# Two graph layers with top-2 experts: the setup of layer 1 and of the routers moved to the entry, and the expert slots' gathers held to TensorE's pace

## The chip, the cores and the metric

The kernel runs on one core of a Trainium2 chip (trn2). A core has TensorE for matmuls (PE in the rows; its weight loads are PEld), VectorE (DVE), ScalarE (ACT), GpSimd (POOL) and SyncE (SP). They run their own instruction streams and meet only at semaphores. SP and POOL issue the transfers here: SP the regular ones, POOL the indirect ones (gathers and scatters). The metric is the device time of one execution in microseconds, lower is better.

## The reference, cut to what matters

Two layers work on x of 128 graphs x 64 nodes x 256 features, that is 8192 tokens.

```python
# each layer
x = x + gnn(layernorm(x), adj, W, a)      # softmax over a graph's neighbours, then elu
x = x + ffn(layernorm(x), router, ...)    # the 2 best of 8 experts for each token
# layer 0's ffn: gelu experts 256 -> 256 -> 256, router_w is (8, 256), result added to its input
# layer 1's gnn: scores through a leaky relu; its ffn: relu experts 256 -> 512 -> 256, Wg is (256, 8), with biases bg and bias
```

## The kernel before, in words

Each layer has four stages: attention over the graphs, normalising the tokens and routing them, sorting the token-expert pairs into slots, and the experts' products slot by slot.

**Attention.** The 64 tiles of 128 tokens go in 8 groups of 8 tiles. For group g the instruction streams are written out by hand: PE turns x (`turn_x`), multiplies by W (`project`), forms the edge scores (`edges`, lines 778 and 779, into PSUM bank 4), turns the probabilities (`turn_probs`) and multiplies by them (`attend`). DVE does `soft`, `normalise_probs`, the additions to x and the statistics (`first_stats`, `first_norm`) two groups ahead. POOL makes the inverse root of the variances (`inverse_root`), the mask (`no_edges`), the diagonal that `edges` needs (`diagonal`, L583), and cuts expert weights into two half-precision parts. W is centred beforehand: PE sums its columns into bank 4 (`column_sums`), and DVE's `centre_weights` subtracts the mean and computes W times a. For layer 0 that happens at the entry. For layer 1 it happens in group 3 of layer 0, and the routers' preparation (two small transposes on PE, then `router_setup` on DVE) in group 5. In both, PE waits for DVE's signal `setup_dve` before it may write the next edge scores into bank 4.

**Loads.** SP issues in order: W and a of layer 0, the first two of 16 pieces of x, two pieces of the adjacency, W and a of layer 1, the other 14 pieces of x, the small vectors (b1 of both layers, both routers, the gate's two biases), and then adjacency and weights as they come free.

**Slots.** A slot is 256 token-expert pairs, mostly of one expert. Layer 0 has 68 slots (64 and 4 mixed ones), layer 1 two phases of 36. PE runs, for slot s: `output(s)` (L971), `turn_over(s + 3)` (L940, eight transposes of gathered rows), `hidden(s + 2)` (L957). In layer 0 PE's loop holds four slots.

POOL gathers the rows of each slot with two indirect transfers of 128 rows: in layer 0 from `split_tokens` (1 KB a row, L664) into a ring of four slots, in layer 1's phase one from `token_rows` (2056 bytes a row, L675) into a ring of eight. A gather waits until its place in the ring is free: in layer 0 until the slot four before it has been turned over (`T_mm`), in layer 1 until the row of the slot eight before it has been stored (`kept`). For slots 3 to 7 of both layers there is one more wait, `first_products`: on `h_mm`, which PE raises at the end of each `hidden`; slot s waits until `hidden(s - 3)` has ended. `at(n)` is n plus a constant that all such counters start from. In phase one of layer 1 POOL also issues eight early gathers for phase two (`fetch_early`), one after each of the slots 8 to 15.

Of the kernel before, what the change touches and what calls it, by code (L numbers as in the profile page):

```python
# [15 lines left out]
P = 128  # L16
GRAPHS = 128
NODES = 64
D = 256
KC = D // P  # L20
# [5 lines left out]
E = 8  # L26
# [4 lines left out]
ST = SLOT // P  # L31
# [4 lines left out]
RUN = [n + MIXED for n in BIG]  # L36
# [8 lines left out]
RING = 2 * SU  # L45
EARLY = 4
# [15 lines left out]
def at(n):  # L62

    return n + AHEAD


def build(nc, x_in, adj, W_gnn, a_gnn, router, gate_b, gate_bias, w1, b1, w2, b2, out):

    ctx = ExitStack()
    with ctx:  # L70
# [3 lines left out]
        def sem(name):  # L74
            return ctx.enter_context(nc.semaphore(name))
# [129 lines left out]
        const_ready = sem("const_ready")  # L205
        gnn_in = sem2("gnn_in")
        small_in = sem("small_in")
        b2_in = sem("b2_in")
        setup_dve = sem("setup_dve")
        setup_mm = sem("setup_mm")  # L210
# [149 lines left out]
        def rows_of():  # L360

            return token_rows.rearrange("(t p) c -> p t c", p=P)
# [25 lines left out]
        def _(sp):  # L388
# [27 lines left out]
            load_adj(0)  # L416
            load_adj(1)
            load_gnn(1)
            for c in range(2, TILES // 4):
                load_x(c)  # L420
            with nc.allow_non_contiguous_dma(reason="vectors onto partitions"):
                for L in range(2):
                    base = L * E * HID[0] // P
                    sp.dma_start(b1T[:, base:base + E * HID[L] // P].rearrange("p (e c) -> p e c", e=E),
                                 b1[L].rearrange("e (c p) -> p e c", p=P)).then_inc(small_in, 16)
            sp.dma_start(rt_rows[:], router[0]).then_inc(small_in, 16)
            sp.dma_start(rt_sb[:, KC * E:2 * KC * E].rearrange("p (k n) -> p k n", k=KC),
                         router[1].rearrange("(k p) n -> p k n", p=P)).then_inc(small_in, 16)
            for k, v in enumerate((gate_b, gate_bias)):
                sp.dma_start(gb_bc[:, k * E:(k + 1) * E],  # L430
                             v.rearrange("(one e) -> one e", one=1).to_broadcast([P, E])).then_inc(small_in, 16)
# [72 lines left out]
        def _(pool):  # L504
# [56 lines left out]
            for L in range(2):  # L561
# [89 lines left out]

                def first_products(L, s):

                    if 3 <= s < RING:
                        pool.wait_ge(h_mm[L], at(s - 2))

                def gather(t):
# [44 lines left out]
                if L == 0:  # L702
                    for t in range(STILES[0]):
                        if t == 0:
                            for t_ in range(AHEAD_G):
                                gather(t_)
                        if t + AHEAD_G < STILES[0]:
                            gather(t + AHEAD_G)
                else:
                    pool.wait_ge(x_stored, 16 * GROUPS)  # L710
                    pool.wait_ge(gates_stored, 16)
                    R = RUN[1]
                    for s in range(R):
                        fetch(s)
                        if s == RING:
                            pool.wait_ge(slots_ready[1], at(2))
                        if RING <= s < RING + ST * EARLY:
                            fetch_early(s - RING)
                    phase_written()
                    pool.wait_ge(slots_ready[1], at(3))  # L720
                    for s in range(R, R + EARLY):
                        if s > R:
                            pool.wait_ge(o_mm[1], at(s + 1))
                        fetch(s + EARLY)
                        fetch(s)
                    scatter(R)
                    for s in range(R + 1, 2 * R):
                        scatter(s)
                        if s + RING - 1 < 2 * R:
                            pool.wait_ge(T_mm[1], at(s + 5))  # L730
                            fetch(s + RING - 1)
# [3 lines left out]
        def _(pe):  # L735
# [8 lines left out]
                last.then_inc(setup_mm, 1)  # L744

            column_sums(0)

            def turn_x(L, n, q):

# [53 lines left out]
            for L in range(2):  # L803
# [10 lines left out]
                if L == 1:  # L814
                    turn_x(L, 0, 2)
                turn_x(L, 0, 3)
                project(L, 0, 2)
                project(L, 0, 3)
                edges(L, 0)
                for g in range(GROUPS):  # L820
                    n = g + 1
                    if n < GROUPS:
                        turn_x(L, n, 0)
                        turn_x(L, n, 1)
                        project(L, n, 0)
                        turn_x(L, n, 2)
                        project(L, n, 1)
                        turn_x(L, n, 3)
                    turn_probs(L, g)
                    if L == 0 and g == 3:  # L830
                        pe.wait_ge(sm_ready[L], at(g + 1))
                        column_sums(1)
                    if L == 0 and g == 5:
                        pe.wait_ge(small_in, 16 * 6)
                        pe.wait_ge(const_ready, 3)
                        pe.wait_ge(sm_ready[L], at(g + 1))
                        for c in range(KC):
                            last = nc.tensor.transpose(bank[4][:, c * E:(c + 1) * E], rt_rows[:, c * P:(c + 1) * P], ident[0:E, 0:E])
                        last.then_inc(setup_mm, 1)
                    if n < GROUPS:  # L840
                        project(L, n, 2)
                    attend(L, g, 0)
                    if n < GROUPS:
                        project(L, n, 3)
                    attend(L, g, 1)
                    attend(L, g, 2)
                    if L == 0 and g == 3:
                        pe.wait_ge(setup_dve, 2)
                    if L == 0 and g == 5:
                        pe.wait_ge(setup_dve, 3)  # L850
                    if n < GROUPS:
                        edges(L, n)
                    attend(L, g, 3)
# [141 lines left out]
        def _(act):  # L995
# [65 lines left out]
            for L in range(2):  # L1061
# [127 lines left out]
                if L == 1:  # L1189
                    act.wait_ge(gates_ready[1], at(1))  # L1190
                    with nc.allow_non_contiguous_dma(reason="two gates at the end of each token's row"):
                        act.dma_start(rows_of()[:, :, 2 * D:ROW], gates[:].rearrange("p (t k) -> p t k", k=TOPK)).then_inc(gates_stored, 16)
                act.wait_ge(slots_ready[L], at(1))
                first = of_slots(act, slot_expert, L, phase(0, L, 2), 1)
                for s in range(2):
# [5 lines left out]
        def _(dve):  # L1201
# [8 lines left out]

            def router_setup():

                dve.wait_ge(const_ready, 3)
                dve.wait_ge(setup_mm, 3)
                ch.mark(V.tensor_copy(rt_sb[:, 0:KC * E], bank[4][:, 0:KC * E]))
                ch.wait()
                ch.mark(ts(rt_sb[:], rt_sb[:], WSCALE, None, ALU.mult))
                ch.wait()
                rt3 = rt_sb[:].rearrange("p (c e) -> p c e", e=E)
                rt16_3 = rt16[:].rearrange("p (c e) -> p c e", e=2 * E)  # L1220
                ch.mark(V.tensor_copy(rt16_3[:, :, 0:E], rt3))
                ch.wait()
                tt(rt16_3[:, :, E:2 * E], rt3, rt16_3[:, :, 0:E], ALU.subtract).then_inc(setup_dve, 1)

            def centre_weights(L):

                dve.wait_ge(setup_mm, L + 1)
                for c in range(KC):
                    ch.mark(stt(wg(L, c, 0, D), bank[4][:, 0:D], -1.0 / D, wg(L, c, 0, D), ALU.mult, ALU.add))
                ch.wait()  # L1230
                for c in range(KC):
                    for j in range(2):
                        ch.mark(stt(junk, wg(L, c, 0, D), 1.0, a_rows[:, (2 * L + j) * D:(2 * L + j + 1) * D], ALU.mult, ALU.mult,
                                    accum_out=wg(L, c, D + j, 1)))
                        ch.wait()
                dve.sem_inc(setup_dve, 1)
# [130 lines left out]
            for L in range(2):  # L1367
# [5 lines left out]
                for g in range(2):  # L1373
                    for h in range(2):
                        if L == 1:
                            add_outputs(g, h)
                            if g == 0:
                                first_rstd(4 * h, 4)
                        else:
                            first_stats(L, g, h)  # L1380
                    if L == 0:
                        first_norm(L, g)
                for g in range(GROUPS):
                    ahead = g + 2 < GROUPS
                    soft(L, g)
# [11 lines left out]
                    if L == 0:  # L1397
# [7 lines left out]
                        add_exp(L, g, 1)  # L1405
                        if ahead:
                            first_norm(L, g + 2)
                        if g == 3:
                            centre_weights(1)
                        if g == 5:  # L1410
                            router_setup()
                        add_relu(L, g, 2)
                        add_exp(L, g, 2)
                    else:
# [59 lines left out]
                for a in range(2):  # L1474
                    ch.mark(stt(by_pair(lg, a), by_pair(bank[6 + a][:], 0), 1.0 / WSCALE, by_pair(lg2, a), ALU.mult, ALU.add))
                if L == 1:
                    ch.wait()
                    ch.mark(tt(te(lg), te(lg), rows(gb_bc[:, 0:E], TILES), ALU.add))
                    ch.wait()
                    ch.mark(tt(te(lg), te(lg), rows(gb_bc[:, E:2 * E], TILES), ALU.add))  # L1480
# [283 lines left out]
```

## Time and profile before

| what | value |
|---|---|
| runs, median of 3 | 1343.88 us (1340.86 to 1344.32) |
| the profiled execution | 1342.8 us |
| its span, first to last instruction | 1341.1 us |
| mean granted TensorE clock (1 is full) | 0.872 |
| PE busy | 1068.5 us (80%) |
| DVE busy | 955.8 us (71%) |
| POOL busy | 704.8 us (53%) |
| ACT busy | 550.7 us (41%) |

The trace is of the one profiled execution, so its stretches add up to its span and not to the median. Busy shares are averages over stages with different limits. Times in the rows are us from the span's start; a line number L is one of the kernel before. A row of the timeline gives start, duration, engine, line, operation, output and inputs, how many instructions were merged, and in brackets how long the engine stood idle before it and what ended that.

### The profile page before, as it was taken

How to read it: one execution, taken by the hardware profiler on the slowest of the kernel's cores; microseconds unless marked ns; L12 is line 12 of the kernel's file. 1: busy time of each engine (PE TensorE's matmuls, PEld its weight loads, DVE VectorE, ACT ScalarE, POOL GpSimd, SP SyncE). 2: the span in 40 equal slices, each digit the busy share in tenths (PEclk: the TensorE clock that was granted, in tenths of full speed). 3: DMA queues.
4: the chain of work that ended last, by engine and by line, in shares of the span. 5: the costliest groups of instructions: out<-in, count | busy, mean ns of one | idle time of the engine just before them, and what ended most of it. 6: DMA issues, size and time to landing. Idle time of an engine off the chain costs nothing. (4 is left out here: it accounts for less than half of the span.)

```text
span 1341.1 us, 31628 instructions
## 1 busy us (share of the span) xinstructions
PE 1068.5 (80%) x9392; PEld 893.9 (67%) x9393; DVE 955.8 (71%) x1855; ACT 550.7 (41%) x1229; POOL 704.8 (53%) x752
## 2 busy tenths in 40 slices
PE   6989758158999994568777387569999999899995
PEld 4767547147888884346556274359889988788984
DVE  3787778966777773569998797947767766566663
ACT  2655467732222221477777485212222232222221
POOL 3466667026666662778771182036533206677773
PEclk9999855559999998788889757679999999899998
DMA  8411125004555554335543453437766725444440
GB/s 271 84 48 33 43 92 188 1 27 151 170 162 168 160 165 126 95 103 164 158 135 101 126 185 129 34 95 230 229 186 184 179 81 147 120 137 138 138 142 20
DMA packets 126095, 172.53 MB, mean 129 GB/s; under 512 B 35109, under 2 KB 94000, under 8 KB 125744
## 3 DMA queue, kind: packets, MB, share of 16 engines
q0 software_dynamic: 28288, 83.03, 22.6%
q1 hardware_dynamic: 89504, 88.22, 20.5%
q10 hardware_dynamic: 8208, 0.07, 0.9%
q8 instruction: 53, 0.87, 0.3%
q14 instruction: 42, 0.34, 0.1%
HBM read 100.87 MB, written 71.44 MB: 128 GB/s over the span
## 5 line engine op out<-in xcount | busy, mean ns | idle before, releaser
L1180 ACT ACTIVATE arena<-bank,b1T 128x256 f32<-128x256 f32 (+1 forms) x464 | 175.9, 457 | 512.8 <-PE bank L957 512.8
L971 PE MATMUL bank<-WREG,arena 128*128 x2544 | 300.9, 273 | 15.2 <-issue 10.3
L957 PE MATMUL bank<-arena,WREG 128*128 128x256 f16 (+1 forms) x2784 | 310.9, 266 | 2.6 <-DVE arena L1679 2.5
L971 PEld LDWEIGHTS bank<-WREG,arena 128*128 128x128 f16 x2544 | 245.5, 98 | 51.5 <-issue 21.8
L957 PEld LDWEIGHTS bank<-arena,WREG 128*128 x2784 | 252.0, 99 | 31.8 <-issue 3.9
L1685 DVE CAST arena<-arena 128x1024 f16<-128x1024 f32 (+1 forms) x140 | 81.6, 583 | 190.9 <-ACT arena L1180 190.8
L664 POOL DMA_INDIRECT arena<-split_tokens,gather_row x136 | 134.9, 992 | 134.7 <-DVE gather_row L1668 58.4
L771 PE MATMUL bank<-wg_sb,arena 128*128 128x258 f32 x512 | 144.6, 432 | 44.0 <-ACT arena L1003 38.7
L593 POOL DMA_INDIRECT WREG<-expert_outputs,pos_both x128 | 127.1, 993 | 63.9 <-issue 36.8
L675 POOL DMA_INDIRECT X<-token_rows,gather_row x72 | 72.9, 1012 | 165.5 <-DVE scatter_row L1673 67.4
L771 PEld LDWEIGHTS bank<-wg_sb,arena 128*128 128x128 f32 x512 | 106.0, 216 | 67.8 <-ACT arena L1003 40.6
L1687 DVE TENSOR_TENSOR arena<-arena 128x1024 f16<-128x1024 f32 (+1 forms) x140 | 135.4, 967 | 4.8
L675 POOL DMA_INDIRECT X<-first_rows,gather_row x72 | 79.9, 1110 | 71.7 <-DMA first_rows<-X 49.0
L1679 DVE COPY arena<-bank 128x1024 f16<-128x1024 f16 x140 | 95.4, 683 | 27.2 <-PE bank L940 20.4
L1697 DVE SCALAR_TENSOR_TENSOR arena<-bank,b_bc 128x512 f32<-128x512 f32 (+1 forms) x152 | 96.6, 642 | 5.2 <-PE bank L971 5.2
L645 POOL TENSOR_TENSOR arena<-arena 128x512 f16<-128x512 f32 x64 | 75.4, 1187 | 46.3 <-DVE arena L1449 46.3
L692 POOL DMA_INDIRECT out<-X,scatter_row x72 | 79.7, 1107 | 37.0 <-issue 19.5
L859 PE MATMUL bank<-ident,arena 128*128 128x128 f16 x512 | 65.2, 307 | 37.1 <-POOL arena L645 36.0
L1014 ACT ACTIVATE arena<-bank,minus_one,cols 128x258 f32<-128x258 f32 x128 | 71.8, 566 | 39.2 <-PE bank L771 29.0
L1271 DVE SCALAR_TENSOR_TENSOR X<-WREG,cols,X 128x256 f32<-128x256 f32 x128 | 62.4, 546 | 32.7 <-DMA WREG<-expert_outputs,pos_both 32.1
L859 PEld LDWEIGHTS bank<-ident,arena 128*128 128x128 f16 x512 | 48.7, 138 | 42.3 <-POOL arena L645 39.1
L799 PE MATMUL bank<-arena 128*128 128x256 f32 x256 | 69.6, 406 | 8.4 <-DVE X L1352 5.6
(205 smaller groups left out, 1527.5 us busy)
## 6 DMA issues: line engine op xcount, KB each, us to landing
first_rows<-X SPq DMA_DIRECT2D x72, 257.0 KB, 4.2
expert_outputs<-arena SPq DMA_DIRECT2D x68, 256.0 KB
X<-in_x SPq DMA_DIRECT2D x16, 512.0 KB, 6.0
split_tokens<-arena SPq DMA_DIRECT2D x16, 512.0 KB, 2.9
stage_w<-in_L_ffn_W SPq DMA_DIRECT2D x16, 512.0 KB, 4.4
token_rows<-X SPq DMA_DIRECT2D x8, 1024.0 KB, 6.9
token_rows<-arena SPq DMA_DIRECT2D x16, 512.0 KB, 3.6
stage_w<-in_L_ffn_w SPq DMA_DIRECT2D x16, 256.0 KB, 2.7
```

Source lines behind the costliest of these rows:

```text
L593: nc.gpsimd.indirect_dma_start(out=ring0[:, o:o + D], out_offset=None, in_=yslots, in_offset=bass.IndirectOffsetOnAxis(ap=pos_i[k][:, t:t ...
L664: nc.gpsimd.indirect_dma_start(out=gat[:, u * 512:(u + 1) * 512], out_offset=None, in_=table, in_offset=bass.IndirectOffsetOnAxis(ap=gathe ...
L675: nc.gpsimd.indirect_dma_start(out=token_row(ST * j + a, 0, ROW), out_offset=None, in_=first_rows if f else token_rows, in_offset=bass.Ind ...
L771: last = mm(Wh_bank(t), xT[:, b:b + P], wg(L, c, 0, WA), start=c == 0, stop=c == KC - 1)
L859: last = nc.tensor.transpose(bank[q % 2][:, j * (P // 2):(j + 1) * (P // 2)].bitcast(F16), y16[:, (8 * q + j) * P:(8 * q + j + 1) * P], id ...
L957: last = mm(hb, w1_at(L, ea, wh, kc, fc), tT[:, tb:tb + width], start=n == 0, stop=n == 3 * KC - 1)
L971: last = mm(ob[a], hsrc[:, h0:h0 + P], w2_at(L, e[a % len(e)], wh, fc), start=fc == 0 and n == 0, stop=fc == FC - 1 and n == 2)
L1180: ins = A(hid[:, h0:h0 + width], bank[2 + 2 * (u % 2) + fc // 2][:, b0:b0 + width], ACT.Gelu if L == 0 else ACT.Relu, bias=cut(b1T, ea * F ...
L1679: V.tensor_copy(tT[:, (u % 2) * 4 * SLOT:(u % 2 + 1) * 4 * SLOT], bank[u % 2][:].bitcast(F16)).then_inc(T_ev[L], 1)
L1685: V.tensor_copy(hid_hi[:, hb:hb + FC * SLOT], hid[:, hb:hb + FC * SLOT]).then_inc(h_high[L], 1)
L1687: tt(hid_lo[:, hb:hb + FC * SLOT], hid[:, hb:hb + FC * SLOT], hid_hi[:, hb:hb + FC * SLOT], ALU.subtract).then_inc(h_split[L], 1)
L1697: ins = stt(o_sb[:, o0:o0 + width].rearrange("p (a d) -> p a d", d=D), bank[6 + u % 2][:, a * width:(a + 1) * width].rearrange("p (a d) -> ...
```

## The change

1. The two router loads (`rt_rows`, `rt_sb`) are issued ahead of the last 14 pieces of x, with a semaphore of their own, `routers_in`; the semaphore `small_in` of the other vectors is now waited for by ACT ahead of each layer's slots and by DVE where the gate's biases are added.
2. PE's column sums of layer 1 and the router's transposes come at layer 0's entry, before `project(0, 2)`; the transposes go into the upper half of bank 4. PE waits for all of DVE's setup (`setup_dve` at 3) once, before the first `edges`. DVE centres layer 1's weights and prepares the routers after the second `first_norm`, ahead of the first `soft`. Groups 3 and 5 lose these parts and their waits.
3. `first_products` holds for every slot from 3 on: all of layer 0 and all of layer 1's phase one.
4. The eight early gathers follow the slots 16 to 23 in place of 8 to 15.

```diff
@@ SP
             load_gnn(1)
+            sp.dma_start(rt_rows[:], router[0]).then_inc(routers_in, 16)
+            with nc.allow_non_contiguous_dma(reason="router columns onto partitions"):
+                sp.dma_start(rt_sb[:, KC * E:2 * KC * E].rearrange("p (k n) -> p k n", k=KC),
+                             router[1].rearrange("(k p) n -> p k n", p=P)).then_inc(routers_in, 16)
             for c in range(2, TILES // 4):
                 load_x(c)
...
-            sp.dma_start(rt_rows[:], router[0]).then_inc(small_in, 16)
-            sp.dma_start(rt_sb[:, KC * E:2 * KC * E].rearrange("p (k n) -> p k n", k=KC),
-                         router[1].rearrange("(k p) n -> p k n", p=P)).then_inc(small_in, 16)
@@ POOL
-                    if 3 <= s < RING:
+                    if 3 <= s < (RUN[1] if L else SLOTS[0]):
                         pool.wait_ge(h_mm[L], at(s - 2))
...
-                        if RING <= s < RING + ST * EARLY:
-                            fetch_early(s - RING)
+                        if 2 * RING <= s < 2 * RING + ST * EARLY:
+                            fetch_early(s - 2 * RING)
@@ PE
+            def turn_router():
+                pe.wait_ge(routers_in, 32)
+                for c in range(KC):
+                    last = nc.tensor.transpose(bank[4][:, D + c * E:D + (c + 1) * E], rt_rows[:, c * P:(c + 1) * P], ident[0:E, 0:E])
+                last.then_inc(setup_mm, 1)
...
                 turn_x(L, 0, 3)
+                if L == 0:
+                    column_sums(1)
+                    turn_router()
                 project(L, 0, 2)
                 project(L, 0, 3)
+                if L == 0:
+                    pe.wait_ge(setup_dve, 3)
                 edges(L, 0)
...
-                    if L == 0 and g == 3:
-                        pe.wait_ge(sm_ready[L], at(g + 1))
-                        column_sums(1)
-                    if L == 0 and g == 5:
-                        pe.wait_ge(small_in, 16 * 6)
-                        pe.wait_ge(const_ready, 3)
-                        pe.wait_ge(sm_ready[L], at(g + 1))
-                        for c in range(KC):
-                            last = nc.tensor.transpose(bank[4][:, c * E:(c + 1) * E], rt_rows[:, c * P:(c + 1) * P], ident[0:E, 0:E])
-                        last.then_inc(setup_mm, 1)
...
-                    if L == 0 and g == 3:
-                        pe.wait_ge(setup_dve, 2)
-                    if L == 0 and g == 5:
-                        pe.wait_ge(setup_dve, 3)
@@ ACT
+                act.wait_ge(small_in, 16 * 4)
                 act.wait_ge(slots_ready[L], at(1))
@@ DVE
-                dve.wait_ge(const_ready, 3)
+                dve.wait_ge(routers_in, 32)
                 dve.wait_ge(setup_mm, 3)
-                ch.mark(V.tensor_copy(rt_sb[:, 0:KC * E], bank[4][:, 0:KC * E]))
+                ch.mark(V.tensor_copy(rt_sb[:, 0:KC * E], bank[4][:, D:D + KC * E]))
...
-                dve.wait_ge(setup_mm, L + 1)
+                dve.wait_ge(setup_mm, 1 + 2 * L)
...
                         first_norm(L, g)
+                if L == 0:
+                    centre_weights(1)
+                    router_setup()
                 for g in range(GROUPS):
...
-                        if g == 3:
-                            centre_weights(1)
-                        if g == 5:
-                            router_setup()
...
                 if L == 1:
+                    dve.wait_ge(small_in, 16 * 4)
```

## Rows read from the trace of the kernel before

**Rows 1.** Busy time by stretch, expert slots: us, busy by engine, PEclk, DMA share, GB/s.

```profile
303.41:320.55 17.14, 14.27 (x140) 12.03 (x141) 10.48 (x18) 3.55 (x9) 10.63 (x11) 1.00 0.44 134
320.55:511.38 190.83, 186.46 (x1946) 166.78 (x1944) 140.56 (x239) 50.88 (x124) 116.40 (x118) 1.00 0.56 164
903.78:923.03 19.25, 19.25 (x191) 17.40 (x189) 12.70 (x19) 6.27 (x16) 10.59 (x10) 1.00 0.64 190
```

The columns of busy time are PE, PEld, DVE, ACT and POOL, each with its number of instructions.

**Rows 2.** The same view, layer 0's attention groups 2 to 5, softmax to softmax.

```profile
64.65:81.73 17.08, 15.98 (x101) 12.39 (x100) 14.89 (x37) 10.71 (x20) 12.05 (x21) 1.00 0.18 47
81.73:104.84 23.11, 16.96 (x94) 12.51 (x94) 17.84 (x47) 9.89 (x18) 16.56 (x31) 0.88 0.13 35
104.84:123.61 18.77, 18.07 (x112) 14.17 (x111) 15.77 (x37) 11.63 (x21) 8.71 (x11) 0.97 0.18 43
123.61:143.94 20.33, 16.04 (x92) 11.90 (x92) 15.99 (x42) 9.89 (x18) 14.43 (x30) 0.92 0.09 27
```

**Rows 3.** Timeline, groups 3 and 5: DVE's setup and PE's edges behind it.

```profile
98.27 0.75 DVE L1229 SCALAR_TENSOR_TENSOR wg_sb<-bank,wg_sb 128x256 f32<-128x256 f32 x2
101.03 0.50 PEld L778 LDWEIGHTS bank<-b_bc,same_graph 128*128 128x128 f32 x2 [5.52 <-DVEq L1236]
...
139.50 0.17 DVE L1215 COPY rt_sb<-bank 128x16 f32<-128x16 f32 x1
140.40 0.50 PEld L778 LDWEIGHTS bank<-b_bc,same_graph 128*128 128x128 f32 x2 [3.67 <-DVE rt L1223]
```

**Rows 4.** Timeline, layer 0's entry and the SP issues of the routers.

```profile
18.57 2.90 DVE L1261 BATCH_NORM_STATS2 stats<-X 128x6 f32<-128x256 f32 x8 [2.06 <-DMA X<-in_x]
...
22.67 0.20 POOL L552 TENSOR_TENSOR cols<-cols 128x8 f32<-128x8 f32 x1 [1.30 <-DVE cols L1302]
...
27.03 1.72 PE L778 MATMUL bank<-b_bc,same_graph 128*128 128x512 f32 x2 [2.96 <-POOL b_bc L583]
...
37.38 2.64 SPq L426 DMA_DIRECT2D rt_rows<-in_L_ffn_router_w  x1
...
40.06 0.38 SPq L427 DMA_DIRECT2D rt_sb<-in_L_ffn_Wg  x1
```

**Rows 5.** Timeline, start of layer 0's slots: POOL's gathers and PE's turns.

```profile
291.90 0.97 POOL L664 DMA_INDIRECT arena<-split_tokens,gather_row  x1 [0.30 <-issue]
...
294.74 1.03 PE L940 MATMUL bank<-ident,arena 128*128 128x128 f16 x8 [7.20 <-DMA arena<-split_tokens,gather_row]
...
303.41 0.94 POOL L664 DMA_INDIRECT arena<-split_tokens,gather_row  x1 [1.51 <-PE bank L957]
...
305.03 0.61 PE L940 MATMUL bank<-ident,arena 128*128 128x128 f16 x8
...
308.32 0.62 PE L940 MATMUL bank<-ident,arena 128*128 128x128 f16 x8
...
311.02 0.94 POOL L664 DMA_INDIRECT arena<-split_tokens,gather_row  x1 [0.97 <-PE bank L957]
...
312.11 0.62 PE L940 MATMUL bank<-ident,arena 128*128 128x128 f16 x8 [0.55 <-DMA arena<-split_tokens,gather_row]
312.27 1.08 POOL L664 DMA_INDIRECT arena<-split_tokens,gather_row  x1 [0.30 <-issue]
...
315.34 0.62 PE L940 MATMUL bank<-ident,arena 128*128 128x128 f16 x8
```

**Rows 6.** Line 940 between 320 and 512 us: durations in ns, first and last start.

```profile
L940 PE MATMUL bank<-ident,arena x488: 219/219/219, 320.6 to 511.8; 128*128 128x128 f16 x163
```

**Rows 7.** Timeline, layer 1's phase one, slots 4 and 5.

```profile
905.97 0.61 PE L940 MATMUL bank<-ident,X 128*128 128x128 f16 x8
...
909.47 0.94 POOL L675 DMA_INDIRECT X<-token_rows,gather_row  x1 [3.26 <-PE bank L957]
...
911.65 0.61 PE L940 MATMUL bank<-ident,X 128*128 128x128 f16 x8
```

**Rows 8.** Line 675 between 940 and 1080 us: issue to landing.

```profile
DMA to landing us min/median/max: 3.7/5.0/6.6
```

More of the change, by code:

```diff
@@ L207, in build @@
         small_in = sem("small_in")
+        routers_in = sem("routers_in")
         b2_in = sem("b2_in")
```

## The prediction

> **What bounds the kernel now.** I read three views. The first was the page's engine shares: TensorE (PE) is busy 80% of the span, and the rest is lost in stretches of their own, so each edit has to be judged in its own stretch. The second was the busy time by stretch. In the expert slots PE is the limit: from the turn of slot 7 to the turn of slot 67 of layer 0 it is busy 186.46 of 190.83 us, and in the first slots of layer 1 19.25 of 19.25 [rows 1]. The stretch 303.41 to 320.55 is different: PE is busy only 14.27 of 17.14, at the same full clock (1.00, 2.4 GHz) [rows 1]. These are the slots in which the wait that the change extends already stands. In the attention groups of layer 0 an undisturbed group takes 17.08 us (one row stands for the three of them), and the ones with g = 3, 4 and 5 take 23.11, 18.77 and 20.33 [rows 2]. The third view was the timeline of those places. In groups 3 and 5 PE stands 5.52 and 3.67 us before its edge matmuls and is released by the end of the VectorE (DVE) setup [rows 3].
>
> **Setup out of the groups.** Column sums, two small transposes, `centre_weights(1)` and `router_setup` leave groups 3 and 5, and with them PE's two waits. I price this by whole groups: (23.11 + 18.77 + 20.33) - 3 x 17.08 = 11.0 us [rows 2]. Group 4 has no setup of its own; its 1.69 us too much follow a group in which the clock fell to 0.88 [rows 2], and I take them to go with the cause. If they stay, the saving is 9.3. I take -11.0.
>
> **Setup into the entry.** PE's four column-sum matmuls and two transposes go where PE later stands idle 2.96 us for the diagonal made by GpSimd (POOL) [rows 4]; that wait hides them. DVE's part follows the second `first_norm`, which ends just before POOL starts its inverse root at 22.67 [rows 4]. Centring took 101.03 - 98.27 = 2.8 us and the router setup 140.40 - 139.50 = 0.9 [rows 3], so DVE would be done at 22.67 + 3.7 = 26.4 where PE starts its edges at 27.03 [rows 4]. So the work itself is covered, by 0.7 us. Without that cover it would cost up to 3.7. What isn't covered is the queue. On SP the two router transfers now stand ahead of the fourteen remaining loads of x, and DVE already waits 2.06 us for the first of these (at 18.57) [rows 4]. Everything behind it moves along: statistics, POOL's root, the diagonal, PE's edges. An SP issue took 0.38 us for `rt_sb`, and 2.64 for `rt_rows` behind a backlog [rows 4]. So the shift is 0.8 to 3.0 us. I take 1.5, nearer to the lower end because the queue is short there, and above it because POOL's root will now run beside DVE's centring. PE now waits for the router transfers themselves too; its 2.96 us of idle time is how late they may be without further harm. Taking the router loads away from behind the loads of x only shortens SP's later queue, for which nothing waits.
>
> **The pace in layer 0's slots.** This term decides. Before, from slot 8 on, a slot's two gathers wait only until the slot four earlier is turned over, four slots before their data are needed. Now gathers s wait until `hidden(s-3)` has ended, as in slots 3 to 7 today. Behind this wait on POOL stand only later gathers; who waits for them is PE's `turn_over(s)`. What that costs can be read in the old slots [rows 5]:
> - from PE's turn of slot 4 (308.32) to the first gather of slot 6 (311.02) pass 2.70 us: the rest of the turn, `hidden(3)` and the signal's way to POOL. That this gather waits for PE's L957 is in its row.
> - from there to the turn of slot 6 (315.34) pass 4.32 us: 1.25 to the second gather's start (312.27) and 3.07 until its data are there.
> So turn(s+2) can't come sooner than 7.02 us after turn(s). The pair before, 305.03 to 312.11, gives 7.08, with PE visibly waiting for the gather [rows 5]. I take 7.05 for two slots. Unpaced, 60 slots took 190.83 us [rows 1], and the 488 transposes in that stretch are 61 turns without one wait [rows 6]; two slots are thus 6.36. The stretch contains PE's short loop pauses, and they fit inside the longer loop, so I don't add them. 30 x 7.05 = 211.5, less 190.8: +20.7 us.
> Bounds: the shortest time from a second gather to a turn is 294.74 - 291.90 = 2.84, with nothing else moving [rows 5]; that makes the loop 2.70 + 1.25 + 2.84 = 6.79, and the cost +12.9. Slot 4's gather took 308.32 - 303.41 = 4.91 instead of 4.32 [rows 5]: loop 7.61, cost +37.5. I stay at 7.05, because two loops out of two show it.
> The Trainium skill, "DMA: Bandwidth & Descriptors", section "Anatomy of one DMA — SWDGE (gpsimd) path", fits a transfer issued by GpSimd as about 2.0 us plus its bytes over 436 GB/s; for 128 rows of 1 KB that would be 2.3 us, and counted from the second gather's start the loop would be 6.25, short enough to cost nothing. The row has 3.07 where the page has 2.3, and the measurement decides.
>
> **The pace in layer 1's phase one.** The same wait now holds for slots 8 to 35. Here a slot is longer: the turn of slot 4 (905.97) leads to the first gather of slot 6 at 909.47, 3.50 later [rows 7], the second follows 1.25 later, and two slots are 2 x 5.68 = 11.36 (from 903.78 to 923.03, the paced slots, PE is never idle [rows 1]). So the second gather has 11.36 - 4.75 = 6.6 us to land. Landing took 3.7 to 6.6, median 5.0, measured while more gathers were in flight [rows 8]. I take 0. If landings were longer by what slot 4 of layer 0 was longer than slot 6 (0.59), every pair would lose that: 14 x 0.59 = +8.3. The eight early fetches move from slots 8 to 15 to slots 16 to 23. They are the same POOL instructions at 1.25 us each, three in a slot of 5.68, and nothing needs them before phase two. The stretch they leave has no wait to give back, so: 0.
>
> **Other waits.** ACT's and DVE's new waits on the small vectors stand hundreds of microseconds behind those loads: 0.
>
> **Sum.** 1342.8 (the profiled execution; its span is 1341.1, and 1.7 lie around it) - 11.0 + 1.5 + 20.7 + 0 = 1354.0. The median of the runs is 1.1 above the profiled one, so I predict 1355.1. What this measurement can tell from no change is about 0.3%, or 4 us.
>
> **The rivals.**
> - *The pace costs nothing in layer 0, and the groups' saving is all that is left: faster.* It needs the first gather to reach its turn in 6.36 - 2.70 = 3.66 us or less. That would be 1355.1 - 20.7 = 1334.4. For it speaks that gathers no longer run ahead and share fewer moments with the stores; against it that the fastest case at all, with nothing moving, took 1.25 + 2.84 = 4.09 [rows 5]. Chance 7%. The figure of the Trainium skill's page "DMA: Bandwidth & Descriptors" given above would lead here.
> - *Landing stays at slot 4's 4.91 us in most slots:* 1355.1 + (37.5 - 20.7) = 1371.9. For it: the DMA share in the steady slots was 0.56 and in the paced ones 0.44 [rows 1]. Against: two of three paced landings were shorter. 10%.
> - *Layer 1's phase one binds too:* 1355.1 + 8.3 = 1363.4. For it, the longest landing only just fits; against, the paced slots there show PE never idle. 6%.
> - *The groups' waits come back elsewhere*, because POOL or DVE is as late with the first setup gone as with it: 1355.1 + 11.0 = 1366.1. Against: three undisturbed groups run at 17.08. 5%.
> - *As summed:* 72%, with its own range 1346 to 1366.
>
> **How the numbers follow.** The time is that of the last case. The low end 1346 is the sum with the cheapest loop and entry (1342.8 - 11.0 + 0.8 + 12.9 + 1.1 = 1346.6); the high end 1370 takes in the two middle rivals and stops short of slot 4's landing throughout. Left out are the first rival's 7% and most of the second's 10%. Faster by over 0.3% (under 1339.9) is the first rival: 7%. Within 0.3% (up to 1347.9) is only the cheap end of the main case: 5%. Slower: 88%.
>
> **What the profile after will show.** Groups of 17.1 us throughout, without PE waiting for DVE setup at L778. The first softmax of layer 0 some 1.5 us later than now, and DVE's centring of layer 1 ahead of it. In layer 0's slots the turns in pairs 7.05 us apart, PE waiting for the gather about once a slot, POOL's first gather released by L957 in each slot, the clock still at 1.00, and turn 7 to turn 67 at about 211 us in place of 191. Layer 1's phase one unchanged. I would be wrong if the steady gathers landed in under 2.4 us from the second one's start, or if the short waits lowered the clock, which they didn't do between 303 and 320 us.

## The result, and the profile after

The changed kernel takes 1362.04 us in the median (1359.47 to 1367.76, 7 runs) against 1342.32 for the kernel before in the same comparison (1340.15 to 1344.32, 8 runs). The ratio is 1.0152, with a 95% interval of 1.0134 to 1.0170: 19.7 us slower. The prediction said slower by 11.2, and 1355.1 us.

The profiled execution of after took 1359.42 us, its span is 1357.7. Line numbers from here on are those of the kernel whose trace is shown; in after the gathers of layer 0 are L666 (before: L664), the edges L787 (before: L778). First the busy time by stretch of after: the slots of layer 0 from the turn of slot 7 to the turn of slot 67, then the attention groups 3 to 5 of layer 0, softmax to softmax. They answer to [rows 1, 2].

```profile
306.61:530.67 224.06, 191.51 (x1946) 164.75 (x1944) 140.72 (x240) 50.89 (x124) 117.20 (x118) 1.00 0.48 140
79.37:96.45 17.08, 15.98 (x101) 12.38 (x100) 15.25 (x38) 10.71 (x20) 12.05 (x21) 1.00 0.17 47
96.45:113.52 17.07, 15.98 (x101) 12.39 (x100) 15.24 (x37) 10.70 (x20) 12.04 (x21) 1.00 0.17 48
113.52:130.60 17.08, 15.98 (x101) 12.39 (x100) 15.24 (x38) 10.71 (x20) 12.06 (x21) 1.00 0.09 31
```

The reader should see two opposite movements. The three groups that had taken 23.11, 18.77 and 20.33 us now take 17.08 each, at full clock. The 60 slots take 224.06 us instead of 190.83, with the same number of PE instructions and still at clock 1.00: PE now stands idle for 32.55 us in a stretch in which it stood for 4.37. The other 5.05 us of the difference are PE's busy time (191.51 against 186.46). Part of that is overlap that is lost at each wait: where nothing waits, an output of 1.47 us is followed by the next turn 1.31 us after its start (426.69 and 428.00). The rest of the 5.05 us was not followed.

Next the timeline of after at the entry, where the setup now stands; it answers to [rows 3, 4].

```profile
16.92 2.89 DVE L1262 BATCH_NORM_STATS2 stats<-X 128x6 f32<-128x256 f32 x8 [1.39 <-DMA X<-in_x]
...
20.82 0.75 DVE L1230 SCALAR_TENSOR_TENSOR wg_sb<-bank,wg_sb 128x256 f32<-128x256 f32 x2
...
24.33 0.19 DVE L1224 TENSOR_TENSOR rt<-rt_sb,rt 128x32 f16<-128x32 f32 x1
...
24.89 1.06 POOL L585 TENSOR_TENSOR b_bc<-stacked_id,arena 128x512 f32<-128x512 f32 x1
...
26.04 1.10 PE L787 MATMUL bank<-b_bc,same_graph 128*128 128x512 f32 x2 [3.06 <-issue]
...
28.04 0.69 DVE L1329 SCALAR_TENSOR_TENSOR arena<-no_edge,bank 128x512 f32<-128x512 uint8 x1 [3.51 <-PE bank L788]
```

DVE's setup for layer 1 and the routers lies between 20.82 and 24.52. POOL's diagonal ends at 25.95, and PE's edges start at 26.04: POOL still comes last, as in [rows 4]. DVE waits 1.39 us for the third piece of x, where it waited 2.06 before, so no delay by the two router transfers ahead of that piece shows.

Then the timeline of after in the steady slots, PE's turns (L940), hidden (L957) and output (L971) with POOL's two gathers of the slot turned at 432.01. It answers to [rows 5].

```profile
424.93 0.61 PE L940 MATMUL bank<-ident,arena 128*128 128x128 f16 x8
...
427.63 0.95 POOL L666 DMA_INDIRECT arena<-split_tokens,gather_row  x1 [2.14 <-PE bank L957]
...
428.00 0.61 PE L940 MATMUL bank<-ident,arena 128*128 128x128 f16 x8
...
428.88 1.08 POOL L666 DMA_INDIRECT arena<-split_tokens,gather_row  x1 [0.30 <-issue]
...
432.01 0.62 PE L940 MATMUL bank<-ident,arena 128*128 128x128 f16 x8 [0.78 <-DMA arena<-split_tokens,gather_row]
...
435.10 0.62 PE L940 MATMUL bank<-ident,arena 128*128 128x128 f16 x8
...
435.56 1.47 PE L957 MATMUL bank<-arena,WREG 128*128 128x256 f16 x12
...
438.26 1.48 PE L971 MATMUL bank<-WREG,arena 128*128 x12 [1.23 <-issue]
...
439.58 0.61 PE L940 MATMUL bank<-ident,arena 128*128 128x128 f16 x8
```

From the turn at 424.93 to the first gather of the slot two later pass 2.70 us, and from there to that slot's turn at 432.01, for which PE waited 0.78 us, 4.38: a loop of 7.08 us. The prediction had 7.05. The next pair, 428.00 to 435.10, gives 7.10, though the row there shows no idle time of PE. But the turn after that, at 439.58, comes 4.48 us later and not 3.5, and between lies an idle time of PE that is no wait for a gather: 1.23 us ahead of the output, put down to "issue". PE's waits of after between 330 and 500 us (sum, count, longest) show that this is regular:

```profile
PE bank L971 <- issue: 15.5, 12, 1.7
...
PE bank L940 <- DMA arena<-split_tokens,gather_row: 9.3, 12, 1.1
```

Twelve times in 170 us is once in four slots, the length of PE's loop in layer 0. In layer 1's phase one, the waits of after between 904 and 1125 us, and the landing of its gathers between 957 and 1100 us (about the same slots as in [rows 8]):

```profile
PE bank L940 <- DMA X<-token_rows,gather_row: 7.6, 1, 7.6
```

```profile
DMA to landing us min/median/max: 3.6/4.0/6.3
```

The one wait is that of the first slot, and it was 7.6 us before too. The landing is shorter than in [rows 8]; that fewer gathers in flight are the reason was not shown.

### The profile page after: what moved, and what is told of

Read it like the earlier page. It is cut to its first block and busy times, and to the rows that moved or that the text cites. A ratio compares the mean times of both kernels' runs of the same rounds, so it can differ in the third digit from the quotient of the medians.

```text
span 1357.7 us, 31716 instructions
## 1 busy us (share of the span) xinstructions
PE 1065.4 (78%) x9392; PEld 886.3 (65%) x9393; DVE 952.9 (70%) x1855; ACT 550.1 (41%) x1229; POOL 707.1 (52%) x752
## 5 line engine op out<-in xcount | busy, mean ns | idle before, releaser
L971 PE MATMUL bank<-WREG,arena 128*128 x2544 | 302.2, 273 | 30.7 <-issue 26.6
L957 PE MATMUL bank<-arena,WREG 128*128 128x256 f16 (+1 forms) x2784 | 311.4, 266 | 2.3 <-DVE arena L1680 2.3
L971 PEld LDWEIGHTS bank<-WREG,arena 128*128 128x128 f16 x2544 | 245.8, 98 | 68.2 <-issue 37.9
L957 PEld LDWEIGHTS bank<-arena,WREG 128*128 x2784 | 252.2, 99 | 32.1 <-issue 3.9
L666 POOL DMA_INDIRECT arena<-split_tokens,gather_row x136 | 135.1, 993 | 173.0 <-PE bank L957 90.0
L780 PE MATMUL bank<-wg_sb,arena 128*128 128x258 f32 x512 | 139.3, 419 | 48.2 <-ACT arena L1003 41.2
L677 POOL DMA_INDIRECT X<-token_rows,gather_row x72 | 77.4, 1075 | 177.6 <-PE bank L957 94.9
L780 PEld LDWEIGHTS bank<-wg_sb,arena 128*128 128x128 f32 x512 | 100.7, 206 | 72.0 <-ACT arena L1003 43.2
L1272 DVE SCALAR_TENSOR_TENSOR X<-WREG,cols,X 128x256 f32<-128x256 f32 x128 | 59.9, 526 | 32.7 <-DMA WREG<-expert_outputs,pos_both 32.1
```

The costliest lines, as they stand in the source:

```text
L666: nc.gpsimd.indirect_dma_start(out=gat[:, u * 512:(u + 1) * 512], out_offset=None, in_=table, in_offset=bass.IndirectOffsetOnAxis(ap=gathe ...
L677: nc.gpsimd.indirect_dma_start(out=token_row(ST * j + a, 0, ROW), out_offset=None, in_=first_rows if f else token_rows, in_offset=bass.Ind ...
L780: last = mm(Wh_bank(t), xT[:, b:b + P], wg(L, c, 0, WA), start=c == 0, stop=c == KC - 1)
L957: last = mm(hb, w1_at(L, ea, wh, kc, fc), tT[:, tb:tb + width], start=n == 0, stop=n == 3 * KC - 1)
L971: last = mm(ob[a], hsrc[:, h0:h0 + P], w2_at(L, e[a % len(e)], wh, fc), start=fc == 0 and n == 0, stop=fc == FC - 1 and n == 2)
```

## The experiments

The theory after the result: the wait in layer 0's slots is the whole of the loss; close to two thirds of it are the 7.05 us loop as predicted, and most of the rest is the pause at the head of PE's four-slot loop, which was mostly hidden before and is not any more. The rivals: the gathers land late in some slots (slot 4's case), the moved setup costs something at the entry, or layer 1 pays.

**The wait of layer 0 alone.** The kernel before with only this edit:

```diff
-                    if 3 <= s < RING:
+                    if 3 <= s < (RING if L else SLOTS[0]):
```

> The kernel before with one edit: first_products holds for every slot from 3 on in layer 0, and for slots 3 to 7 as before in layer 1; setup, early gathers and loads stand where they stood. Theory (the wait alone makes the loss): 1342.3 + 33.2 = 1375.5 us, turn 7 to turn 67 at about 224 us as in the changed kernel, PE's pause ahead of every fourth output about 1.2 us. Rival (the loss of the changed kernel comes partly from the setup at the entry or from layer 1's part, and the wait costs what the prediction had): 1342.3 + 20.7 = 1363.

Measured: 1372.18 us against 1338.89, ratio 1.0246 (1.0225 to 1.0268), +33.3 us. The busy time by stretch from turn 7 to turn 67:

```profile
319.30:542.43 223.13, 191.37 (x1946) 164.66 (x1944) 140.78 (x240) 50.89 (x124) 117.22 (x118) 1.00 0.48 141
```

This one line of code makes the stretch 32.3 us longer than in [rows 1], as in after. The whole loss comes from it.

**The setup alone.** After, with `first_products` and the early fetches as before:

```diff
-                    if 3 <= s < (RUN[1] if L else SLOTS[0]):
+                    if 3 <= s < RING:
...
-                        if 2 * RING <= s < 2 * RING + ST * EARLY:
-                            fetch_early(s - 2 * RING)
+                        if RING <= s < RING + ST * EARLY:
+                            fetch_early(s - RING)
```

> The changed kernel with first_products back to slots 3 to 7 in both layers and the early gathers back to slots 8 to 15: only the setup and the router loads are moved. Theory (the attention of layer 0 gives back 11.0 us in its groups and about 2 at the entry): 1342.3 - 13 = 1329.3, groups of 17.1 us, layer 0's slots at 190.8 from turn 7 to turn 67. Rival (the saving needs the later slots to be slow, or part of it is given back in the routing stage): 1335 to 1342.

Measured: 1329.28 us, ratio 0.9918 (0.9894 to 0.9942), -9.6 us. Its busy time by stretch, one of its groups and turn 7 to turn 67:

```profile
98.40:115.47 17.07, 15.99 (x101) 12.41 (x100) 15.23 (x37) 10.71 (x20) 12.05 (x21) 1.00 0.19 48
308.69:499.82 191.13, 186.46 (x1946) 166.66 (x1944) 141.01 (x240) 50.88 (x124) 116.30 (x117) 1.00 0.57 163
```

The groups are as in after and the slots as before. The moved setup is a gain by itself.

**Layer 1's pace without layer 0's.** After, with the wait kept in layer 1 only:

```diff
-                    if 3 <= s < (RUN[1] if L else SLOTS[0]):
+                    if 3 <= s < (RUN[1] if L else RING):
```

> The changed kernel with first_products back to slots 3 to 7 in layer 0 alone; layer 1's phase one keeps the wait for every slot and the early gathers stay at slots 16 to 23. Theory (layer 1's part is free): the same as with the setup alone, 1329 within 3 us. Rival (layer 1's part costs, as its longest landings just fit): 3 to 9 us more than with the setup alone.

Measured: 1329.18 us, ratio 0.9915 (0.9893 to 0.9937), 0.1 from the kernel above. Layer 1's pace and the later early fetches cost nothing and bring nothing that the intervals of some 3 us either way would show.

**One slot more of lead.** After, with the wait of layer 0 one slot looser from slot 8 on (slot s waits for `hidden(s - 4)`):

```diff
-                        pool.wait_ge(h_mm[L], at(s - 2))
+                        pool.wait_ge(h_mm[L], at(s - 2 if L or s < RING else s - 3))
```

> The changed kernel with layer 0's wait one slot looser from slot 8 on: gathers s wait for hidden(s-4) in place of hidden(s-3), so they still keep PE's pace. Theory (the two-slot loop of 7.05 us is what binds, and PE's longer pause at the loop's head comes from PE standing in that wait): one slot of 3.2 us more of room is enough, no wait for gathers from slot 8 on, the pause back at 0.5 us, turn 7 to turn 67 at 191 us, total about 1329. Rival (it is pacing as such that costs, through gathers and stores now moving at the same moments): turn 7 to turn 67 stays above 210 us.

Measured, one execution: 1331.98 us, where before took 1338.89. Busy time from turn 7 to turn 67, and PE's waits between 330 and 500 us:

```profile
308.45:499.45 191.00, 186.47 (x1946) 166.63 (x1944) 138.53 (x240) 50.88 (x124) 116.27 (x118) 1.00 0.57 164
```

```profile
PE bank L971 <- issue: 3.8, 12, 0.3
```

The loss is gone, and with the waits for gathers the long pauses have gone as well: 3.8 us in twelve loop heads instead of 15.5. So the pause is no fixed price of the loop; it grows when the gathers are late.

**One slot less of lead.** The kernel before, with the wait from slot 8 on set to `hidden(s - 2)`:

```diff
-                    if 3 <= s < RING:
-                        pool.wait_ge(h_mm[L], at(s - 2))
+                    if 3 <= s < (RING if L else SLOTS[0]):
+                        pool.wait_ge(h_mm[L], at(s - 2 if L or s < RING else s - 1))
```

> The kernel before with the wait for every slot of layer 0, and one slot tighter from slot 8 on: gathers s wait for hidden(s-2). Theory (the time from hidden's end to the turn is a latency that binds): now turn(s+1) can't come sooner than about 7.05 us after turn(s), so turn 7 to turn 67 is about 60 x 7.05 = 423 us in place of 191, total about 1572. The register load at the loop's head should be partly swallowed, as PE stands waiting in every slot. Rival (the wait only reorders transfers, and what was lost is a fixed toll for each slot): about twice the loss of the wait as changed, 1342 + 66 = 1408.

Measured, one execution: 1644.75 us, beyond what the theory gave. Busy time over 88 gathers (44 slots), and two turns of the timeline:

```profile
342.18:700.65 358.47, 217.35 (x1409) 158.90 (x1409) 108.06 (x176) 36.94 (x88) 88.06 (x88) 0.77 0.21 64
```

```profile
399.27 0.62 PE L940 MATMUL bank<-ident,arena 128*128 128x128 f16 x8 [3.88 <-DMA arena<-split_tokens,gather_row]
399.73 2.14 PE L957 MATMUL bank<-arena,WREG 128*128 128x256 f16 x12
...
402.64 0.94 POOL L664 DMA_INDIRECT arena<-split_tokens,gather_row  x1 [5.45 <-PE bank L957]
...
406.70 0.62 PE L940 MATMUL bank<-ident,arena 128*128 128x128 f16 x8 [2.52 <-DMA arena<-split_tokens,gather_row]
```

A slot takes 358.47 / 44 = 8.15 us, and every turn waits for its gather: the loop goes through the gather, as the theory has it. The size was missed because PE, standing 2.2 to 4.2 us ahead of every turn, was granted a mean clock of 0.77 here (part of the stretch at 1.2 GHz): `hidden` takes 2.14 us in place of 1.47 in the rows shown and 2.40 in the mean, and the gather waits for its end. The whole miss lies there: over 46 slots, from a turn to the next first gather pass 3.85 us in the mean, where the prediction's loop had 2.70, and from that gather to its turn 4.33, about as predicted (4.32). Of the 1.15 us more, 0.93 are `hidden`.

**The loop head every eighth slot.** If the pause belongs to the head of the loop, a loop of eight slots has it half as often. After, with:

```diff
-TURN = (SU, 2 * SU)
+TURN = (2 * SU, 2 * SU)
...
-                        loop_wait(pe, gathered[u % SU], i * (16 * ST) + 16 * ST * (u // SU + 1))
+                        loop_wait(pe, gathered[u % SU], i * (2 * 16 * ST) + 16 * ST * (u // SU + 1))
...
-                        loop_wait(dve, stored[u % SU], i * 16 + 16 * (u // SU + 1))
+                        loop_wait(dve, stored[u % SU], i * (2 * 16) + 16 * (u // SU + 1))
```

> The changed kernel with layer 0's loop holding eight slots in place of four, so that its head (PE loads the next slots' registers) comes half as often. Theory (with the wait in force PE's instruction stream can't run ahead, so each head costs its whole 1.2 to 1.4 us, of which about 0.5 a head lies beyond what the two-slot loop of 7.05 would take): from 14.6 us for four slots to 28.7 for eight, turn 7 to turn 67 at about 220 in place of 224, total 1358. Rival (the larger pause is a wait for transfers or for another engine and has nothing to do with the head): the pauses stay every fourth slot or move elsewhere, turn 7 to turn 67 stays at 224.

Measured: 1367.08 us against 1340.64, ratio 1.0202 (1.0183 to 1.0221), +26.4. Turn 7 to turn 67, the timeline at one head, and the register load there (its duration in ns and its start):

```profile
306.21:537.81 231.60, 196.99 (x1945) 167.60 (x1945) 140.53 (x240) 50.90 (x124) 115.62 (x119) 0.98 0.47 136
```

```profile
348.12 1.47 PE L957 MATMUL bank<-arena,WREG 128*128 128x256 f16 x12
351.63 2.08 PE L971 MATMUL bank<-WREG,arena 128*128 x12 [2.04 <-issue]
```

```profile
L335 PEldq TENSOR_LOAD <-slot_block x1: 1563/1563/1563, 349.3 to 349.3; - x1
```

The place was right: the pauses moved to every eighth slot. The size was wrong: in the middle of the stretch each is 2.0 to 2.3 us long now, and the eight-slot head's load of ten registers takes 1.56 us where the four-slot head's six take 0.82. The five eight-slot periods from 323.16 to 476.94 take 30.76 us in the mean, 2.56 more than four loops of 7.05; half as many pauses with more than twice the excess are no gain, and this expectation failed. Not all of it is idle time: of the 7.5 us by which the stretch is longer than that of after, 5.5 are PE's busy time (196.99 against 191.51). Behind the pause of 2.04 us the output takes 2.08 us in place of 1.48, and the granted clock is 0.98 over the stretch.

**The eight-slot loop with free gathers.** The setup-alone kernel with the same three lines:

> The setup moved, layer 0's and layer 1's gathers free from slot 8 on as before, and layer 0's loop of eight slots. Theory (a head costs 0.45 us where PE's stream runs ahead; 17 heads become 10): 3 us less than with the setup alone, 1326. Rival (a longer loop body costs more instruction fetching than the heads give): 1329 or more.

Measured: 1327.07 us against 1340.64, ratio 0.9892 (0.9866 to 0.9918). Without the pace the longer head costs nothing in total: its pauses are 0.6 us each, at every eighth slot, where the four-slot head has about 0.3 at every fourth.

**Only two gathers of four paced.** The last test of the pause. After, with the wait left out for two slots in four, so that the turn ahead of the loop head finds its rows already there:

```diff
-                    if 3 <= s < (RUN[1] if L else SLOTS[0]):
+                    if 3 <= s < (RUN[1] if L else SLOTS[0]) and (L or s < RING or s % SU in (0, 3)):
```

> The changed kernel, but from slot 8 on in layer 0 the wait holds only for slots whose number leaves 0 or 3 when divided by 4; the two slots turned over last ahead of the loop's head (1 and 2) gather right behind their neighbours. Theory (PE's register load at the head is late because its instruction stream stands at the gather wait of the turns just ahead of it): the pause ahead of every fourth output falls back to about 0.5 us though two slots of four are still paced; four slots take two unpaced ones and one loop of 7.05, about 13.2 us, turn 7 to turn 67 near 197, total about 1336. Rival (the longer pause comes from something else in the paced kernel, such as where transfers and POOL's work fall): the pause stays at 1.2 and turn 7 to turn 67 near 208, total about 1346.

Measured: 1342.60 us against 1339.60, ratio 1.0020 (1.0006 to 1.0034); turn 7 to turn 67 takes 202.46 us. The timeline of PE around one loop head, and the register load in it:

```profile
409.05 0.61 PE L940 MATMUL bank<-ident,arena 128*128 128x128 f16 x8
409.50 1.47 PE L957 MATMUL bank<-arena,WREG 128*128 128x256 f16 x12
411.57 1.48 PE L971 MATMUL bank<-WREG,arena 128*128 x12 [0.59 <-issue]
413.22 0.62 PE L940 MATMUL bank<-ident,arena 128*128 128x128 f16 x8 [0.17 <-DMA arena<-split_tokens,gather_row]
```

```profile
L335 PEldq TENSOR_LOAD <-slot_block x1: 830/830/830, 410.1 to 410.1; - x1
```

The load starts 0.6 us into `hidden` and most of it is covered; the pause is 0.59 and in other heads down to 0.15. That part of the theory held. The total did not come out cleanly: 202.46 us lies between the two expectations. The first twelve periods of four slots take 13.30 us in the mean, near the theory's 197 / 15 = 13.1, and the last three 14.91, 13.26 and 14.64. In the first of these, PE waits 1.44 us at one turn (471.30); ahead of it POOL had stood 2.16 us between the two gathers of that slot. The same pause is in after, and is shown below.

**The best of what was found.** The setup alone, and the setup with the eight-slot loop, measured once more side by side:

> The moved setup alone, as in the second run, to have it beside the next one on the same chip: 1329, ratio 0.992.

> The moved setup with free gathers and layer 0's loop of eight slots. If fewer loop heads are worth their 0.45 us each: about 3 us under the moved setup alone; if the longer register load of a head of eight slots takes it back: the same as that.

Measured against 1339.60: the setup alone 1329.55, ratio 0.9920 (0.9904 to 0.9937); with the eight-slot loop 1326.38, ratio 0.9891 (0.9872 to 0.9911). Both beat both kernels. That the second beats the first is likely, 3.2 us and in both comparisons, but the intervals overlap.

## Why the prediction was right, and where its size was off

The direction and the mechanism were right. Of the rivals none came true. The pace was not free (1334.4). Nor did landing stay at slot 4's 4.91 us (1371.9): a steady slot shows 4.38 from its first gather to the turn that waits for it. Layer 1 did not bind, and the groups' waits did not come back. The figure of the Trainium skill's page "DMA: Bandwidth & Descriptors", section "Anatomy of one DMA — SWDGE (gpsimd) path", would have led to the first of these rivals. From the second gather's start to the turn that waited for it the trace of after has 432.01 - 428.88 = 3.13 us, not 2.3, and the measurement decides.

- *Setup out of the groups*, predicted -11.0. From the first softmax to the last, before took 160.71 - 30.50 = 130.21 us and after 146.61 - 28.04 = 118.57: -11.6. Group 4's excess went too, so the bound of 9.3 was not needed.
- *Setup into the entry*, predicted +1.5. From PE's first column sums to the first softmax, before took 22.67 us and the wait-alone kernel, whose entry is that of before, 21.67. The kernels with the moved setup took 21.2 (after), 22.41 (setup alone), 22.18 (layer 1's pace) and 22.70 (looser). That is a spread of one execution to the next, and no shift in it. Up to PE's edges before and after take the same 19.20 us (7.83 to 27.03 and 6.84 to 26.04); all of the 1.47 us between them lies from there to the softmax (30.50 - 27.03 = 3.47 us against 28.04 - 26.04 = 2.00). There the granted clock was 0.56 in before (27.00 to 30.50 us) and 1.00 in after (26.00 to 28.00), but with the setup alone it was 0.70 (26.00 to 28.00), so the moved setup is not shown to be the reason. The work was hidden, as said; the queue on SP, which was priced, shows no delay of the piece of x for which DVE waits.
- *The pace in layer 0*, predicted +20.7, measured 224.06 - 190.83 = +33.2. This term was mis-sized, and the failing sentence is: "The stretch contains PE's short loop pauses, and they fit inside the longer loop, so I don't add them." The two-slot loop itself is 7.08 us. Fifteen periods of four slots at 14.1 would be 211.5; the periods of after sum to 12.6 more. Eleven in the middle have 0.55 or so each, together 6.1. The first has 1.65; its loop head stands 1.85 us, with a register load of 1.48. The last three, near the mixed slots, have 4.8, and the pause at the head is not all of that. In the first of them the turn of a slot waits longer because POOL had stood 2.16 us between that slot's two gathers:

```profile
484.93 0.95 POOL L666 DMA_INDIRECT arena<-split_tokens,gather_row  x1 [2.16 <-issue]
...
487.89 0.62 PE L940 MATMUL bank<-ident,arena 128*128 128x128 f16 x8 [1.07 <-DMA arena<-split_tokens,gather_row]
```

A pause of 2.16 us stands at that place in the wait-alone and the two-of-four kernel as well; in the looser one (2.17) no wait of PE follows. What it is stays open, as does the split of the rest of the 4.8 us.

- Why the pause did not fit: before, PE's instruction stream had run ahead of its matmuls when it came to the loop head. The timeline of before at one head, and its register load:

```profile
342.94 1.47 PE L957 MATMUL bank<-arena,WREG 128*128 128x256 f16 x12
...
344.69 1.48 PE L971 MATMUL bank<-WREG,arena 128*128 x12 [0.27 <-issue]
```

```profile
L334 PEldq TENSOR_LOAD <-slot_block x1: 820/820/820, 343.3 to 343.3; - x1
```

The load of six registers takes 0.82 us and starts at 343.3, 0.4 us after the start of the last `hidden`; 0.27 us of idle time is left. In after the same load:

```profile
L335 PEldq TENSOR_LOAD <-slot_block x1: 818/818/818, 436.8 to 436.8; - x1
```

It starts at 436.8, 1.2 us after the start of `hidden` at 435.56. The stream had stood at the turn's wait for its gather (the weight load of the turn at 435.10 starts with it, that of the turn at 428.00 0.11 us ahead), so it reached the loop head only as fast as the matmuls were issued, and 1.23 us of idle time followed. The four slots then take 14.65 in place of 14.10: of the 0.96 by which the pause grew, some 0.4 went into the slack and 0.55 shows. The two slots with the head had taken 6.57 us before (3.07 and 3.50), and with 0.96 more they are beyond the loop of 7.05. The looser wait, the eight-slot loop and the two gathers of four agree on where the pause sits and that the wait at the turn brings it about.

- *Layer 1's phase one*, predicted 0: shown, 0.1 us between the two kernels that differ in it. The longest landing did fit.
- *What the profile was to show.* Groups of 17.1, pairs of turns 7.08 apart (every second one; the pairs with a loop head take 7.57) and the clock at 1.00 are there. Not there: the first softmax 1.5 later, PE's wait for the gather "about once a slot" (it is about once in four slots, twelve of at most 1.1 us), and turn 67 at 211 us.

The sum of what was measured: +33.2 - 11.6 + 0 = +21.6 against +16.6 between the two profiled executions (1359.42 - 1342.8) and +19.7 between the medians. The 5.0 us between the first two lie at the start (the first softmax is 30.50 - 28.04 = 2.5 us earlier in after, counted from the span's start: 1.0 because the first column sums begin at 6.84 and not at 7.83, the rest in the edges, as above), in layer 1's attention and routing (after is 19.4 us behind where they begin and 17.5 at the first turn of layer 1's slots), and behind the last turn (17.9 there, 16.6 at the span's end); no cause was found for the last two. In layer 1's attention the difference lies in two groups, in which DVE's 32 additions of L1271 (after: L1272) take 553 ns each in place of 631; why is open. By medians the wait alone (+33.3) and the setup alone (-9.6) add up to +23.7, 4 us more than they do together; that stays open too. So it is in part luck that the total came as near as it did: by the profiled executions, the pace cost 12.5 us more than predicted, and 0.6 in the groups, 1.5 at the entry and the 5.0 us just named took 7.1 of that back.

## What to carry to other kernels

Before a prefetch is held back to its consumer's pace, add up the whole loop through it (the consumer's end, the issue, the landing, the consumer's turn) and compare it with the time between two uses; here 7.05 us stood against 6.36, and one slot more of lead was free. The consumer here, once it had to wait for its data, also lost the head start of its instruction stream, so a small cost that had been mostly hidden, the loop head, came out on top of that loop. And a change of several parts should be timed in parts: one of these was worth 10 us and another cost 33.

## What the hardware showed that was not expected

- A register load on PE's stream took 0.82 us for six registers, and for ten 1.56 us at a paced loop head but 1.07 with free gathers; why the same load differs stays open. The Trainium skill, "DMA: Bandwidth & Descriptors", section "Latency and other measured facts", gives a floor of about 600 ns for such a load; the trace agrees, with 0.60 us for the shortest on PE's stream in layer 0's slots, in before as in after.
- Gathers held to PE's pace landed sooner: in layer 1's phase one the median went from 5.0 to 4.0 us [rows 8], with no effect on the time.
- Pauses of some 1.2 us in every fourth slot left the clock at 1.00 for the whole stretch, while waits of 2.2 to 4.2 us ahead of every turn went with a mean of 0.77. With pauses of 2.0 to 2.3 us in every eighth slot it was 0.98.
